# The inverse root of the tail's layer norms: logarithm and exponential on ScalarE in place of a square root there and a reciprocal on VectorE

## The chip, the cores and the metric

The program runs on one core of a Trainium2 chip. The metric is the device time of the program in microseconds (us), the median of several runs. TensorE does the matrix products, VectorE and GpSimd the elementwise work, ScalarE the functions (square, root, exponential, Gelu), each of which needs a table that a table load brings in; SyncE issues the DMAs.

## The reference

An audio sequence of 64 clips, 750 steps and 64 features goes through three state-space layers with halving of the sequence in between, which leaves 187 steps. Two residual blocks follow, each behind a layer norm without gain or offset:

```python
def _layernorm(x, axis=-1, eps=1e-05):
    m = jnp.mean(x, axis=axis, keepdims=True)
    v = jnp.var(x, axis=axis, keepdims=True)
    return (x - m) / jnp.sqrt(v + eps)
...
    h = _L0_tok_ref(x, ...)                      # three state-space layers
    h = h + _L0_attn_ref(_layernorm(h), ...)     # gelu projection and a GRU over the steps
    h = h + _L0_ffn_ref(_layernorm(h), ...)      # 8 experts, the best 2 of a router
```

## The kernel before, in words

`ssm` computes the state-space layers in loops over chunks of five steps; it is some 87% of the span. ScalarE asks there, at L440, for the table set `natural_log_exp_and_others` by name, and then uses Exp (L484, L511), Ln (L488), Copy, Abs and Relu.

`tail` does the rest, in this order: the first norm ("t"), the GRU, the second norm ("t2"), the router, the experts. The state is held transposed: 128 partitions are two clips' halves of 64 features, and the columns are tokens, in 12 groups of 512. Each engine has its own program, and semaphores tie them together; the order on an engine is the order written. Nothing between the stages overlaps but a little at the edges: the GRU starts when all groups of the first norm are scaled (`t_xn`), the second norm when the GRU's last state is added (`t_h4`), the router when all groups of the second norm are scaled.

For one group i of a norm: TensorE forms the mean over the features by a matmul with a matrix of 1/64 (L1072) into bank 2 or 3. VectorE subtracts it (L854, "centring") into xT. ScalarE squares (L976). TensorE forms the variance by a second such matmul (L1077) into bank 4 or 5. ScalarE takes the root with eps as bias (L983) into sd. VectorE forms the reciprocal (L860) in place and multiplies xT by it (L862, "scaling"). In the first norm there is work ahead of that: SyncE loads yl (L785), TensorE transposes it (L1065, four per group), and VectorE adds the skip term (L848).

Two buffers alternate (k = i mod 2) for banks, sq, sd and yl, and the programs are skewed. VectorE does per turn in the first norm skip(i+2), centring(i+1), reciprocal(i), scaling(i); in the second the same without the skip. ScalarE does root(i), then square(i+1). TensorE does mean(i+1), in the first norm transposes(i+3), then variance(i). The Square of group i+1 thus stands behind the root of group i on ScalarE, and the variance of group i+1 waits for it.

The GRU (L1021 to L1025 on ScalarE) uses Gelu (L1004), Tanh and Identity; the router one Exp (L1044); the experts Gelu (L1053). Table loads in the tail aren't in the source: they are placed automatically, and the profile puts each at the line of the activation it stands ahead of.

Of the kernel before, what the change touches and what calls it, by code (L numbers as in the profile page):

```python
# [7 lines left out]
ACT = mybir.ActivationFunctionType  # L8
# [628 lines left out]
def tail(nc, io):  # L637

    ctx = ExitStack()
    with ctx:  # L640
        def sb(name, shape, dt=FP32):
            return ctx.enter_context(nc.sbuf_tensor(name, shape, dt))

        def ps(name, shape):
            return ctx.enter_context(nc.psum_tensor(name, shape, FP32))

        def sem(name):
            return ctx.enter_context(nc.semaphore(name))
# [5 lines left out]
        sd = [sb(f"sd{k}", [128, GROUP]) for k in range(2)]  # L654
# [7 lines left out]
        eps = sb("eps", [128, 1])  # L662
# [36 lines left out]
        bank = [ps(f"bank{k}", [128, 512]) for k in range(8)]  # L699
# [11 lines left out]
        S = {n: sem(n) for n in names}  # L711
# [4 lines left out]
        def run2(eng, n, body, start=0):  # L716

            if start == 0:

                body(0, 0, 0)  # L720
                body(1, 1, 1)
                start = 2
            with eng.Fori(start // 2, n // 2) as j:
                for u in range(2):
                    body(j * 2 + u, u, start + u)
            if n % 2:
                body(n - 1, 0, n - 1)
# [11 lines left out]
        def wait(eng, s, value, least):  # L739
            if least > 0:  # L740
                eng.wait_ge(S[s], value)

        def cols(i, n=GROUP, off=0):
            return bass.ds(i * n + off, n)
# [82 lines left out]
        def _(dve):  # L827
# [28 lines left out]

            def scale(pre):
                def body(i, k, i0):
                    dve.wait_ge(S[pre + "_sd"], i + 1)
                    nc.vector.reciprocal(sd[k][:], sd[k][:]).then_inc(S[pre + "_rs"], 1)  # L860
                    dve.wait_ge(S[pre + "_rs"], i + 1)
                    nc.vector.tensor_tensor(xT[:, cols(i)], xT[:, cols(i)], sd[k][:], ALU.mult).then_inc(S[pre + "_xn"], 1)  # L862
                return body
# [103 lines left out]
        @block.scalar  # L967
        def _(act):
            act.wait_ge(S["t_c"], NC_)
            act.wait_ge(S["t_z"], 6)  # L970

            def square(pre):
                def body(i, k, i0):
                    act.wait_ge(S[pre + "_xc"], i + 1)
                    wait(act, pre + "_var", i - 1, i0 - 1)
                    nc.scalar.activation(sq[k][:], xT[:, cols(i)], ACT.Square).then_inc(S[pre + "_sq"], 1)  # L976
                return body

            def root(pre):
                def body(i, k, i0):  # L980
                    act.wait_ge(S[pre + "_var"], i + 1)
                    wait(act, pre + "_xn", i - 1, i0 - 1)
                    nc.scalar.activation(sd[k][:], bank[4 + k][:], ACT.Sqrt, bias=eps[:, 0:1]).then_inc(S[pre + "_sd"], 1)  # L983
                return body

            def norm(pre):
                square(pre)(0, 0, 0)

                def both(i, k, i0):
                    root(pre)(i, k, i0)  # L990
                    square(pre)(i + 1, 1 - k, i0 + 1)
                run2(act, NG - 1, both)
                root(pre)(NG - 1, (NG - 1) % 2, NG - 1)

            act.wait_ge(S["t_c"], NC_)
            norm("t")
            act.wait_ge(S["t_w"], 6)

            def gates(i, k, i0, piece):

                if piece < 2:
                    act.wait_ge(S["t_h1"], i * 2 + (piece + 1))
                    wait(act, "t_gxm", i * 4, i0 * 4)
                    nc.scalar.activation(hg[piece][:], bank[piece][:, 0:GN], ACT.Gelu, bias=b1[:, 0:1]).then_inc(S["t_gel"], 1)  # L1004
                else:
                    act.wait_ge(S["t_gxm"], i * 4 + (piece - 1))
                    wait(act, "t_rn", (i - 1) * GS, (i0 - 1) * GS)
                    b = piece % 2
                    rows, out, bias = (128, grz[k], brz) if piece < 4 else (HALF, gn[k], bn)
                    nc.scalar.activation(out[:, :, PAIRS * b:PAIRS * b + PAIRS], bank[4 + b][0:rows, 0:GN].rearrange("p (s n) -> p s n", s=GS),  # L1010
                                         ACT.Identity, bias=bias[:, 0:1]).then_inc(S["t_gx"], 1)

            for piece in range(PIECES):
                gates(0, 0, 0, piece)

            def gru(i, k, i0, more=True):
                for s in range(GS):
                    m = i * GS + s
                    g_ps = bank[2 + (s + k) % 2]
                    act.wait_ge(S["t_pg"], m + 1)  # L1020
                    nc.scalar.activation(rt[:], g_ps[0:HALF, 0:SEQS], ACT.Tanh, scale=0.5).then_inc(S["t_rz"], 1)  # L1021
                    wait(act, "t_nb", m, i0 * GS + s)
                    nc.scalar.activation(zt[:], g_ps[HALF:128, 0:SEQS], ACT.Tanh, scale=0.5).then_inc(S["t_gz"], 1)
                    act.wait_ge(S["t_rn"], m + 1)
                    nc.scalar.activation(nt[:], nt[:], ACT.Tanh).then_inc(S["t_nt"], 1)  # L1025
                    if more and s - 1 in PIECE_AT:
                        gates(i + 1, 1 - k, i0 + 1, PIECE_AT.index(s - 1))
                    if i0 > 0 and s in (2, 4):
                        state_out(i - 1, 1 - k, i0 - 1, s // 4)

            def state_out(i, k, i0, b):

                act.wait_ge(S["t_hs"], (i + 1) * GS)
                wait(act, "t_h4", i, i0)
                nc.scalar.activation(hx[HALF * b:HALF * b + HALF], hs[k][:, :, PAIRS * b:PAIRS * b + PAIRS], ACT.Copy, scale=0.5).then_inc(S["t_hc"], 1)  # L1035

            run2(act, GC - 1, gru)
            gru(GC - 1, 0, GC - 1, False)
            for b in range(2):
                state_out(GC - 1, 0, GC - 1, b)  # L1040

            norm("t2")
            act.wait_ge(S["t_lg"], 1)
            nc.scalar.activation(pr[:], pr[:], ACT.Exp).then_inc(S["t_ex"], 1)  # L1044

            def experts(i, k, i0):
                for b in range(2):
                    for m in range(4):
                        n = i * 8 + (b * 4 + m)
                        act.wait_ge(S["t_e1"], n + 1)  # L1050
                        if m == 0:
                            wait(act, "t_ps", (i * 2 + (b - 1)) * TILES, (i0 * 2 + b - 1) * TILES)
                        nc.scalar.activation(he[b][:, m, :], bank[m % 2][:], ACT.Gelu, bias=eb1[:, m:m + 1]).then_inc(S["t_eg"], 1)  # L1053
            run2(act, NG, experts)
# [208 lines left out]
```

## Time and profile before

| | us |
|---|---|
| median of 3 runs | 7481.47 (7478.56 to 7483.15) |
| the profiled execution | 7476.97 |
| its span, first to last instruction | 7475.2 |
| VectorE busy | 5816.2 (78%) |
| ScalarE busy | 4772.8 (64%) |
| TensorE busy | 5906.9 (79%) |
| GpSimd busy | 6177.2 (83%) |

The shares are means over stages of very different kinds. The tail begins at about 6475 us; its first norm lies between 6505 and 6575, its second between 7143 and 7205.3.

### The profile page before, as it was taken

The numbers are of one execution on the slowest core, as the hardware profiler recorded it, in microseconds if no ns is written. First come the engines' busy times: TensorE is split into PE (matmuls) and PEld (weight loads), VectorE is DVE, ScalarE is ACT, GpSimd is POOL, SyncE is SP. The second block draws the span as 40 slices with busy tenths as digits, with TensorE's granted clock in tenths as the row PEclk, the third lists the DMA queues.
The fourth block names the chain that finished last, engine by engine and source line by source line (L and its number), as shares of the span: only waits on it lengthen the run. The fifth ranks groups of instructions, "written<-read, shape, count | busy, mean of one in ns | idle before, by whom it ended". The sixth has DMA issues, their size and how long they took to land. (4 is left out here: it accounts for less than half of the span.)

```text
span 7475.2 us, 168062 instructions
## 1 busy us (share of the span) xinstructions
PE 5906.9 (79%) x49521; PEld 3507.4 (47%) x49521; DVE 5816.2 (78%) x7479; ACT 4772.8 (64%) x11257; POOL 6177.2 (83%) x2676
## 2 busy tenths in 40 slices
PE   5777787787777787788777777777878777589979
PEld 3444444444444444444444444444444444356645
DVE  5888888888888888888888888888888888643368
ACT  5767676676776776777666666666767677333322
POOL 6999999999999999999999999999999999500000
PEclk9999999999999999999989899998999899855569
DMA  3222222222222222222333333333333333200000
GB/s 91 56 55 55 55 54 55 56 55 54 54 55 55 55 56 54 55 54 55 76 65 66 64 65 66 66 66 66 68 78 67 66 67 68 61 2 0 0 2 16
DMA packets 1410997, 406.15 MB, mean 54 GB/s; under 512 B 1219953, under 2 KB 1346116, under 8 KB 1409365
## 3 DMA queue, kind: packets, MB, share of 16 engines
q1 hardware_dynamic: 1410133, 395.07, 23.4%
q8 instruction: 488, 8.00, 0.5%
q14 instruction: 376, 3.08, 0.1%
HBM read 273.33 MB, written 121.48 MB: 53 GB/s over the span
## 5 line engine op out<-in xcount | busy, mean ns | idle before, releaser
L341 POOL TENSOR_TENSOR h<-h 128x1024 f32<-128x1024 f32 x2624 | 6123.8, 2379 | 263.8 <-DVE h L398 225.8
L511 ACT ACTIVATE h<-psD 128x480 f32<-128x480 f32 (+1 forms) x6312 | 3481.8, 592 | 1511.7 <-PE psD L602 1428.2
L398 DVE TENSOR_TENSOR h<-h,psX 128x1024 f32<-128x1024 f32 x2630 | 3199.5, 1220 | 1047.5 <-POOL h L341 682.1
L602 PE MATMUL psD<-row,al 128*128 128x160 bf16 x16832 | 2007.2, 242 | 747.4 <-ACT h L511 606.3
L602 PEld LDWEIGHTS psD<-row,al 128*128 128x128 bf16 x16832 | 1324.4, 101 | 1388.4 <-ACT h L511 1095.1
L614 PE MATMUL psC<-h,cz 128*32 128x320 f32 x16832 | 1653.2, 467 | 7.4 <-DVE h L398 4.0
L394 DVE TENSOR_TENSOR psX<-psX,bt 128x1024 f32<-128x1024 f32 x1315 | 1610.3, 1225 | 18.8 <-PE psX L544 17.7
L544 PE MATMUL psX<-rdx,sel 128*128 128x256 bf16 x5260 | 869.8, 289 | 557.3 <-DVE h L398 417.6
L544 PEld LDWEIGHTS psX<-rdx,sel 128*128 128x128 bf16 x5260 | 417.2, 99 | 1241.2 <-issue 739.4
L541 PE MATMUL psX<-ua,ub 128*128 128x256 bf16 x5260 | 877.8, 291 | 49.7 <-DVE h L398 35.9
L541 PEld LDWEIGHTS psX<-ua,ub 128*128 128x128 bf16 x5260 | 599.5, 151 | 503.0 <-DVE h L398 236.9
L816 POOL TENSOR_TENSOR hT<-hx,hT 128x352 f32 (+1 forms) x17 | 15.7, 924 | 652.4 <-ACT hx L1035 652.4
L519 ACT ACTIVATE ysb<-psC 128x320 f32<-128x320 f32 x1052 | 461.3, 439 | 61.2 <-PE psC L614 26.2
L614 PEld LDWEIGHTS psC<-h,cz 128*32 128x32 f32 x16832 | 339.2, 110 | 306.7 <-issue 43.7
L886 DVE SCALAR_TENSOR_TENSOR nt<-rt,bank 64x64 f32<-64x64 f32 x187 | 39.9, 213 | 333.1 <-PE bank L1139 333.1
L823 POOL TENSOR_TENSOR hcp<-hT,xnT 128x512 f32 (+1 forms) x12 | 15.2, 1270 | 274.9 <-PE bank L1175 261.8
L453 ACT ACTIVATE xin<-xin 128x160 f32<-128x160 f32 x113 | 38.1, 337 | 316.0 <-DVE xin L413 252.5
L1021 ACT ACTIVATE rt<-bank 64x64 f32<-64x64 f32 x187 | 40.7, 218 | 260.8 <-PE bank L1138 260.8
L571 PE MATMUL psS<-xin,wbd 128*128 128x160 f32 x526 | 167.1, 409 | 28.1 <-DMA xin<-xT_in 24.4
L479 ACT ACTIVATE zt<-psS,bd,wdt 128x160 f32<-128x160 f32 x263 | 127.4, 485 | 88.9 <-PE psS L572 87.7
L471 ACT ACTIVATE cz<-psS 64x160 f32<-64x160 f32 x526 | 172.2, 327 | 14.7 <-PE psS L560 3.6
L560 PE MATMUL psS<-xin,wbd 128*128 128x160 f32 x526 | 178.0, 433 | 4.3 <-DVE xin L413 2.8
(135 smaller groups left out, 4434.1 us busy)
## 6 DMA issues: line engine op xcount, KB each, us to landing
ub<-ubd SPq DMA_DIRECT2D x526, 90.0 KB
ua<-uad SPq DMA_DIRECT2D x2104, 22.5 KB
row<-ud SPq DMA_DIRECT2D x263, 157.5 KB
row<-ud SPq DMA_DIRECT2D x263, 135.0 KB
ud<-d SPq DMA_DIRECT2D x526, 60.0 KB, 1.9
y<-ysb SPq DMA_DIRECT2D x1315, 16.0 KB, 2.5
yld<-y SPq DMA_DIRECT2D x450, 40.0 KB
row<-ud SPq DMA_DIRECT2D x263, 67.5 KB
```

Source lines behind the costliest of these rows:

```text
L341: nc.gpsimd.tensor_tensor(now, now, before, ALU.mult).then_inc(S["s_u"], 1)
L394: nc.vector.tensor_tensor(spread, spread, b_t, ALU.mult).then_inc(S["s_m"], 1)
L398: nc.vector.tensor_tensor(now, now, new, ALU.add).then_inc(S["s_h"], 1)
L471: nc.scalar.activation(cz[kc][h, :, 0:3:2, 8 * b:8 * b + T].rearrange("p (x a) h t -> p x a h t", a=2), psS[h, zone].rearrange("p (x t a h ...
L511: nc.scalar.activation(hb[ke][:, :, :, :, e0:e0 + ne].rearrange("p a t x e -> p (a t x) e"), psD[i % 2][:, 0:ne * COLS].rearrange("p (e c) ...
L519: nc.scalar.activation(ysb[:, g, :], psC[:, 0:T * HALF], ACT.Copy).then_inc(S["s_ev"], 1)
L541: last = nc.tensor.matmul(out, ub[k][:, :, :, g].rearrange("p b n -> p (b n)"), ua[k][:, :, g, :], start=True, stop=True)
L544: last = nc.tensor.matmul(psX[:, s % 2, j // 2, 256 * (j % 2):256 * (j % 2) + 256], sel[:, j, :], one, start=True, stop=True)
L560: nc.tensor.matmul(psS[:, zone], wbd[:, C_ + ls[1] % 2, :], xin[k][:], start=True, stop=True).then_inc(S["s_cp"], 1)
L571: nc.tensor.matmul(psS[:, zone], wbd[:, Z, :], xin[kx][:], start=True, stop=True)
L602: last = nc.tensor.matmul(psD[i % 2][:, v * COLS:(v + 1) * COLS], al[:, 16 * q + j + v, :], row[k][:, j + v, :], start=True, stop=True)
L614: last = nc.tensor.matmul(psC[32 * j:32 * j + 32, 0:T * HALF], czv[:, 4 * g + j, 16 * h:16 * h + 32], hb[k][:, 2 * g + j // 2, :, 2 * (j % ...
```

## The change

In both norms, per group, the square root on ScalarE and the reciprocal on VectorE go. ScalarE takes the natural logarithm of variance plus eps into sd, waits for its own result, and forms the exponential of -0.5 times it in place, which is the inverse root. VectorE's scaling waits for that. The semaphore `sd`, which also tells TensorE that the variance's bank is free, is now raised by the logarithm, and `rs` by the exponential.

```diff
             def scale(pre):
                 def body(i, k, i0):
-                    dve.wait_ge(S[pre + "_sd"], i + 1)
-                    nc.vector.reciprocal(sd[k][:], sd[k][:]).then_inc(S[pre + "_rs"], 1)
                     dve.wait_ge(S[pre + "_rs"], i + 1)
                     nc.vector.tensor_tensor(xT[:, cols(i)], xT[:, cols(i)], sd[k][:], ALU.mult).then_inc(S[pre + "_xn"], 1)
                 return body
...
                 def body(i, k, i0):
                     act.wait_ge(S[pre + "_var"], i + 1)
                     wait(act, pre + "_xn", i - 1, i0 - 1)
-                    nc.scalar.activation(sd[k][:], bank[4 + k][:], ACT.Sqrt, bias=eps[:, 0:1]).then_inc(S[pre + "_sd"], 1)
+                    nc.scalar.activation(sd[k][:], bank[4 + k][:], ACT.Ln, bias=eps[:, 0:1]).then_inc(S[pre + "_sd"], 1)
+                    act.wait_ge(S[pre + "_sd"], i + 1)
+                    nc.scalar.activation(sd[k][:], sd[k][:], ACT.Exp, scale=-0.5).then_inc(S[pre + "_rs"], 1)
                 return body
```

## Rows read from the trace of the kernel before

**Rows 1.** The page, part 4: the chain's share of the span by line.

```profile
PE bank L1138 2%; PE bank L1175 1%; PE bank L1118 1%; DVE sd L860 1%; PE bank L1160 1%; PE bank L1139 1%; PE bank L1135 1%; PE bank L1110 1%; PE bank L1136 1%; PE bank L1173 0%; ACT nt L1025 0%; DVE nt L888 0%; PE bank L1153 0%; DVE nt L886 0%; SPq L752 0%
```

**Rows 2.** The chain in order of time, first norm: start, us, what.

```profile
6529.29 3.27 DVE sd L860
6533.26 0.68 DVE hT L848
6534.54 3.27 DVE sd L860
```

**Rows 3.** Busy us (instructions) by stretch: first norm, GRU, second norm, experts.

```profile
core 0: us, PE busy (x) PEld busy (x) DVE busy (x) ACT busy (x) POOL busy (x), PEclk, DMA share, GB/s
...
6505.00:6575.00 70.00, 41.71 (x98) 18.13 (x99) 63.07 (x48) 16.98 (x25) 0.00 (x0) 0.77 0.14 40
...
6600.00:7143.00 543.00, 486.96 (x1626) 331.59 (x1626) 180.99 (x905) 190.93 (x666) 14.78 (x16) 0.50 0.00 0
7143.00:7205.00 62.00, 32.37 (x48) 10.16 (x48) 54.84 (x37) 19.24 (x28) 3.46 (x3) 0.75 0.00 0
...
7250.00:7475.00 225.00, 217.35 (x1068) 127.10 (x1068) 186.06 (x287) 61.23 (x89) 12.70 (x10) 0.97 0.05 14
```

**Rows 4.** Timeline of a steady group of the first norm: start, us, instruction.

```profile
6529.21 3.35 DVE L860 RECIPROCAL sd<-sd 128x512 f32<-128x512 f32 x1
...
6529.81 0.60 PE L1065 MATMUL bank<-tident,yl 128*128 128x128 f32 x4
6530.24 1.06 PE L1077 MATMUL bank<-sq,ones 128*128 128x512 f32 x2
...
6532.59 0.69 DVE L862 TENSOR_TENSOR xnT<-xnT,sd 128x512 f32 x1
6533.20 0.74 DVE L848 SCALAR_TENSOR_TENSOR hT<-hT,tdsk,bank 128x512 f32 x1
...
6534.08 2.07 PE L1072 MATMUL bank<-hT,ones 128*128 x2 [2.78 <-DVE hT L848]
6534.45 3.35 DVE L860 RECIPROCAL sd<-sd 128x512 f32<-128x512 f32 x1
...
6535.95 1.06 PE L1065 MATMUL bank<-tident,yl 128*128 128x128 f32 x4
```

**Rows 5.** Timeline of the first norm's start and last scaling.

```profile
6512.63 0.69 ACT L983 ACTIVATE sd<-bank,eps 128x512 f32<-128x512 f32 x1 [0.21 <-PE bank L1077]
6513.22 0.62 ACT L976 ACTIVATE sq<-xnT 128x512 f32<-128x512 f32 x1
...
6515.06 0.69 ACT L983 ACTIVATE sd<-bank,eps 128x512 f32<-128x512 f32 x1 [1.22 <-PE bank L1077]
...
6572.98 0.69 DVE L862 TENSOR_TENSOR xnT<-xnT,sd 128x512 f32<-128x512 f32 x1
```

**Rows 6.** Timeline of the second norm's start and end.

```profile
7148.08 0.63 ACT L976 ACTIVATE sq<-xnT 128x512 f32<-128x512 f32 x1 [3.96 <-DVE xnT L854]
...
7148.73 1.28 ACT L983 ACT_TABLE_LOAD   x1
...
7150.02 0.69 ACT L983 ACTIVATE sd<-bank,eps 128x512 f32<-128x512 f32 x1
...
7197.29 0.63 ACT L976 ACTIVATE sq<-xnT 128x512 f32<-128x512 f32 x1 [1.96 <-DVE xnT L854]
...
7200.08 0.69 ACT L983 ACTIVATE sd<-bank,eps 128x512 f32<-128x512 f32 x1 [2.16 <-PE bank L1077]
...
7200.79 1.28 ACT L1044 ACT_TABLE_LOAD   x1
...
7204.54 0.69 DVE L862 TENSOR_TENSOR xnT<-xnT,sd 128x512 f32<-128x512 f32 x1
```

**Rows 7.** Instructions of L440, L488 (by source line) and L1004's load (timeline).

```profile
L440 ACT ACT_TABLE_LOAD  x1: 1283/1283/1283, 0.8 to 0.8; - x1
...
L488 ACT ACTIVATE psS<-zt x263: 301/322/346, 27.0 to 6398.0; 128x160 f32<-128x160 f32 x132
...
6575.37 1.28 ACT L1004 ACT_TABLE_LOAD   x1 [7.11 <-PE bank L1110]
```

**Rows 8.** DMA issues: line, count, KB each, median us to landing.

```profile
yl<-y SPq DMA_DIRECT2D x11, 256.0 KB, 2.8
```

## The prediction, made before the changed kernel ran

> **What bounds the kernel now.** I read the page first: its chain by line gives the reciprocal of the layer norms, DVE sd L860, 1% of a span of 7475.2 us [rows 1]. So the change works in a corner: the two norms of the tail, twelve groups of 512 columns each. The chain in order of time says what sets a group there: one reciprocal after another, 5.25 us apart [rows 2]. The table by stretches tells how full the engines are: in both norms VectorE is busy about nine tenths, ScalarE a quarter to a third, and TensorE had a mean granted clock of 0.77 and 0.75, that is part of the time at 2.4 and part at 1.2 GHz [rows 3]. The timeline of one steady group shows why VectorE is the bound [rows 4]: reciprocal 3.35 us, then scaling 0.03 us behind it, then the skip of the group two ahead, the centring of the next (in the gap before the following reciprocal), and the next reciprocal starts 5.24 us after the first. Of that only 3.38 us is the reciprocal; the other 1.86 us are work that stays.
>
> **What is removed.** 24 reciprocals of 3.35 us and one of VectorE's two waits per group. With them gone VectorE needs 1.86 us per group and stops being the bound; the question is which chain comes next.
>
> **What is added on ScalarE.** The Ln takes the Sqrt's place, with the same operands (bank, eps), so I cost it at the Sqrt's 0.69 us [rows 5]. The Exp reads and writes the tile sd with a constant scale and no eps: nearest is the Square of the same shape, 0.62 us [rows 5]. It waits for the Ln's own semaphore; the nearest such pair is reciprocal and scaling on VectorE, 0.03 us apart [rows 4]. Behind the Exp on ScalarE stands the next group's Square, and the variance matmul waits for that. So Square, variance matmul, Ln, Exp, next Square form a loop through two engines, which comes next as a bound:
> Square to root 1.84 us (6513.22 to 6515.06), the matmul at full clock in it [rows 5]; Ln to Exp 0.69 + 0.03 = 0.72; Exp to Square 0.62 less an overlap of 0.10 (the Square at 6513.22 starts before the Sqrt of 6512.63 has ended [rows 5]), rounded up to 0.53. Together 3.09 us. VectorE's 1.86 us fit in. So does TensorE at full clock: transposes 0.60, a variance matmul 1.06, a mean of the same shape about 1.06, 2.7 us [rows 4]. At half clock it doesn't: 1.06 + 2.07 for the mean [rows 4] and as much for the variance, 5.20 us. The loads of yl land 2.8 us after issue and run two groups ahead [rows 8], so they hold a step of 3.09 us.
>
> **Table loads.** This is where a price may hide. A load takes 1.28 us, starts 0.02 us behind the Square before it, and the Sqrt follows at once: 7148.73 to 7150.02 [rows 6]. In the kernel before each function that lacks its table gets one automatically, and none is repeated inside a norm. In the recurrence before the tail one load, at L440, serves Exp and 263 Ln [rows 7], but there the code names the joint set by hand. Two consequences, norm by norm:
>
> First norm. The named set is still in force, and Square, Ln and Exp all run from it, as in the recurrence. No load; the one of before goes, at no gain, since it ran while the first variance was still being computed. The first Ln stands where the first Sqrt did, 6512.63; eleven steps and a last Ln, Exp and scaling (0.72 + 0.62 + 0.03 + 0.69 = 2.06) follow. At full clock it ends at 6512.63 + 33.99 + 2.06 = 6548.7; before the last scaling ended at 6573.67 [rows 5]: -25.0 us. At half clock throughout, 5.20 x 11, -1.8. The clock before was full in about 54% of the stage (0.77); that share would give a step of 1 / (0.54/3.09 + 0.46/5.20) = 3.80 and -17.2. TensorE will now be busier, and in the dense experts the clock was 0.97; but in the recurrent stage it was 0.50 with TensorE busy nine tenths too [rows 3], so busy time alone decides nothing. The norm's matmuls are of the experts' wide kind, so I take 80% at full clock: step 3.36, **-22 us**, bounds -25 and -17.
>
> Second norm. Gelu's table is in force, loaded at L1004 [rows 7], so the first Ln needs a load. Which set it brings no row shows. Ends: the joint one, 1 load for the norm; or one without Exp, so that Ln and Exp turn each other out, 24 loads. The automatic loads each stand ahead of the one function that lacked its table, and the author named the joint set where he wanted it; nothing names it here. I take 24. A step is then Square to Ln 1.94, the Ln's load running beside the matmul as at 7148.73 (root waiting on the instruction behind the load); Ln to load 0.71 (7200.08 to 7200.79); load to Exp 1.29; Exp to Square 0.53: 4.47 us [rows 6]. End 7150.02 + 11 x 4.47 + 3.34 = 7202.5, against 7205.23 before [rows 6]: -2.7 us. In a half-clock group the matmul outlasts the load, 2.79 us from Square to root (7197.29 to 7200.08 [rows 6]), 0.85 more; half of the eleven so, by the clock of 0.75, and it is +2.0. I take the middle, **-0.5 us**. The gain of the second norm is thus spent on loads. The load that stood ahead of the router's Exp (7200.79) goes too, for nothing: it ended (7202.07) before the last scaling began (7204.54), and the router's work comes behind that. The Gelu load after it stays.
>
> Sum: -22 - 0.5, about -22.5 us on the profiled execution's 7476.97 us (span 7475.2 and 1.8 around it). That execution lies 4.5 us below the median of the runs, 7481.47, so I put the forecast at 7481.5 - 22.5 = **7459 us**. What the recurrent stage and the experts meet in clock after either norm may shift some us; 0.2% (15 us) is about what can be told from no change.
>
> One rule speaks against the change. The trace's loads show 1.28 us, with 0.02 and 0.01 us at their ends [rows 6]. The Trainium skill ("ScalarE: Activation LUTs", What ACT_TABLE_LOAD costs) puts a switch at about 2.66 us, a drain of 1.38 us included; by its figure 24 switches would cost an estimated 33 us more and the sum would be about +11 us.
>
> **Rivals.**
> (a) One load in the second norm. Both norms then run at the short loop: 7150.02 + 11 x 3.26 + 2.06 = 7187.9, -17 us (3.26 by the same clock share; half clock is 2.07 + 2.07 a group). In all -39 us, 7442. For it: the set exists and serves both [rows 7]. Against: nobody asks for it in the tail. 13%. The Trainium skill (same page, Table sets: the hidden batching unit) says that ln followed by exp takes one load because a joint set has both; by that rule this is the case.
> (b) Loads stand behind the waits, as L1004's did: it started only when the matmul 7.1 us later had ended, 6575.4 [rows 7]. Then the Ln's load is not beside the matmul: step 1.84 + 1.29 + 0.71 + 1.29 + 0.53 = 5.66, second norm +11.6, in all -10, 7471. Against: at L983 the load ran ahead of the wait [rows 6]. 8%.
> (c) Both norms switch, 24 loads each, beside the matmul: the first gains only -8.5 (11 x 4.47 + 3.34 from 6512.63) to +0.8 (0.85 more a group), about -4; in all -4.5, 7477, no change. Against: the set of L440 outlived three loops [rows 7]. 6%.
> (d) Slower: both norms switch and each Ln's load stands behind its wait. Place: ScalarE between variance and Ln. It decides once a step passes 5.24 us in the first norm. At 5.66 the first norm gives 6513.92 + 62.3 + 3.3 = 6579.5, +6, the second +11.6: +17.5, 7499. 5%.
> (e) A switch costs double its row where two tables keep turning each other out, which no row has: 24 x 1.28 = 31 us more, +8, 7490. Against: both loads of [rows 6] are 1.28 us whatever stood before. 3%.
>
> **Numbers.** 65% for the forecast, whose own range is -30 to -15 us, 7451 to 7467; the rest as given. The range takes in (a) and (b) and leaves out (c) to (e) with some slips of clock: 7440 to 7474. Faster by over 0.2%: nearly all of the forecast's 65% and (a), 0.74. Slower: (d) and a slip of (e), 0.06. Within 0.2%: (b), (c) and the forecast's thin edge, 0.20.
>
> **What would show it.** First norm: no table load at all, steps near 3.1 us, each Square waiting for ScalarE itself rather than for VectorE's centring, the Ln waiting for TensorE; last scaling about 22 us earlier. Second norm: two loads a group, 1.28 us each, one beside the variance matmul and one bare between Ln and Exp; its length nearly unchanged. VectorE 80 us less busy, ScalarE about 15 us more from the Exps and 27 from the loads. Wrong it would be made by the set that the second norm loads, by a clock that stays at half in the first, or by an Ln dearer than the Sqrt.

## The result, and the profile after

| | us |
|---|---|
| before, median of 22 runs | 7486.1 |
| changed, median of 22 runs | 7471.5 |
| ratio | 0.9979, interval 0.9972 to 0.9985 |
| forecast | 7459, range 7440 to 7474 |

The change saves 0.21%, about 16 us (11 to 21 by the interval). The forecast was 22.5 us: the direction and the range held, the size was some 7 us too large, and one step behind it missed by more than that.

The two profiled executions can't be compared by their spans, 7475.2 and 7472.6 us. The recurrence, where both kernels are the same, took 9.8 us longer in the second: the tail's first instruction on GpSimd starts at 6475.2 in the one and at 6485.0 in the other. So I read stage by stage, with borders that each trace gives: first centring to last scaling of the first norm, from there to the first centring of the second norm (the GRU), the second norm, the rest. The four stretches before; the columns are those of [rows 3] (length, busy us and instructions of TensorE, its weight loads, VectorE, ScalarE, GpSimd, TensorE's granted clock, where 1.00 is 2.4 GHz throughout and 0.50 is 1.2 GHz, DMA):

```profile
6509.69:6573.67 63.98, 36.49 (x86) 15.22 (x86) 61.57 (x46) 16.98 (x25) 0.00 (x0) 0.79 0.12 34
6573.67:7147.36 573.69, 511.67 (x1703) 346.77 (x1704) 187.08 (x937) 202.68 (x698) 15.70 (x17) 0.51 0.00 0
7147.36:7205.23 57.87, 30.18 (x46) 9.01 (x45) 54.99 (x36) 18.25 (x26) 2.53 (x2) 0.77 0.00 0
7205.23:7475.20 269.97, 251.12 (x1200) 153.46 (x1200) 208.26 (x315) 68.06 (x98) 12.70 (x10) 0.91 0.04 12
```

The same four of the changed kernel:

```profile
6519.48:6559.15 39.67, 28.39 (x86) 11.95 (x86) 22.32 (x34) 22.15 (x36) 0.00 (x0) 0.97 0.19 55
6559.15:7133.97 574.82, 513.50 (x1703) 347.93 (x1704) 186.81 (x937) 202.52 (x698) 15.72 (x17) 0.50 0.00 0
7133.97:7202.65 68.68, 39.18 (x46) 11.63 (x45) 15.65 (x24) 52.93 (x60) 2.53 (x2) 0.62 0.00 0
7202.65:7472.60 269.95, 251.02 (x1200) 153.36 (x1200) 208.38 (x315) 68.09 (x98) 12.74 (x10) 0.92 0.04 12
```

First norm 63.98 to 39.67, **-24.3 us**; GRU +1.1; second norm 57.87 to 68.68, **+10.8 us**; the rest 0. Together -12.4 us, within the interval. One norm gained, and the other gave nearly half of that back. In both VectorE was relieved by some 39 us (61.57 to 22.32, 54.99 to 15.65), so its load doesn't tell them apart; ScalarE's does: 22 us busy in the one, 53 in the other.

The first norm's timeline, one group, answers to [rows 4]:

```profile
6530.18 0.61 ACT L974 ACTIVATE sq<-xnT 128x512 f32 x1
...
6530.85 1.12 PE L1077 MATMUL bank<-sq,ones 128*128 128x512 f32 x2 [0.72 <-ACT sq L974]
...
6532.01 0.69 ACT L981 ACTIVATE sd<-bank,eps 128x512 f32<-128x512 f32 x1 [1.22 <-PE bank L1077]
6532.73 0.63 ACT L983 ACTIVATE sd<-sd 128x512 f32<-128x512 f32 x1
...
6533.27 0.61 ACT L974 ACTIVATE sq<-xnT 128x512 f32 x1
6533.39 0.69 DVE L860 TENSOR_TENSOR xnT<-xnT,sd 128x512 f32 x1 [1.02 <-ACT sd L983]
```

Square, variance, Ln, Exp and the next Square run one behind the other, 3.09 us from Square to Square (6530.18 to 6533.27; 3.24 in some groups), with no load among them. VectorE's scaling now waits for the Exp. Every wait in the loop but the Square's is seen: the matmul waits for the Square, the Ln for the matmul; the Square stands directly behind the Exp.

The second norm, two groups, answers to [rows 6]:

```profile
7144.78 0.61 ACT L974 ACTIVATE sq<-xnT 128x512 f32<-128x512 f32 x1
...
7145.52 2.07 PE L1077 MATMUL bank<-sq,ones 128*128 128x512 f32 x2 [1.61 <-ACT sq L974]
...
7147.69 1.28 ACT L981 ACT_TABLE_LOAD   x1 [2.30 <-PE bank L1077]
7148.99 0.69 ACT L981 ACTIVATE sd<-bank,eps 128x512 f32<-128x512 f32 x1
7149.69 1.28 ACT L983 ACT_TABLE_LOAD   x1
7150.99 0.63 ACT L983 ACTIVATE sd<-sd 128x512 f32<-128x512 f32 x1
7151.52 0.61 ACT L974 ACTIVATE sq<-xnT 128x512 f32 x1
...
7152.15 1.28 ACT L981 ACT_TABLE_LOAD   x1
7152.19 2.07 PE L1077 MATMUL bank<-sq,ones 128*128 128x512 f32 x2 [2.89 <-ACT sq L974]
...
7154.30 0.69 ACT L981 ACTIVATE sd<-bank,eps 128x512 f32<-128x512 f32 x1 [0.86 <-PE bank L1077]
```

Two loads a group, as forecast, but not both groups alike. In the second the Ln's load runs beside the variance (7152.15, the matmul from 7152.19), as at L983 in [rows 6]. In the first ScalarE sits idle for 2.30 us until the variance is done and only then loads: 4.21 us from Square to Ln in place of 2.78. And the variance takes 2.07 us in both, which is half clock. The instructions of the two lines, and ScalarE's waits in the second norm (total, times, longest):

```profile
L981 ACT ACT_TABLE_LOAD  x12: 1283/1283/1283, 7135.3 to 7197.2; - x12
...
L983 ACT ACT_TABLE_LOAD  x12: 1283/1283/1283, 7138.2 to 7200.0; - x12
```

```profile
ACT L981 <- PE bank L1077: 8.3, 4, 2.3
```

All 24 lie in the second norm, and four loads (groups 2, 4, 6, 8) stood behind the variance.

### The profile page after: what moved, and what is told of

Read it like the earlier page. It is cut to its first block and busy times, and to the rows that moved or that the text cites. A ratio compares the mean times of both kernels' runs of the same rounds, so it can differ in the third digit from the quotient of the medians.

```text
span 7472.6 us, 168083 instructions
## 1 busy us (share of the span) xinstructions
PE 5909.6 (79%) x49521; PEld 3506.0 (47%) x49521; DVE 5738.2 (77%) x7455; ACT 4814.2 (64%) x11302; POOL 6180.3 (83%) x2676
## 5 line engine op out<-in xcount | busy, mean ns | idle before, releaser
L884 DVE SCALAR_TENSOR_TENSOR nt<-rt,bank 64x64 f32<-64x64 f32 x187 | 39.8, 213 | 334.9 <-PE bank L1139 334.9
## 6 DMA issues: line engine op xcount, KB each, us to landing
ua<-uad SPq DMA_DIRECT2D x2104, 22.5 KB
```

## The experiments

The theory after the result: the first norm's gain is VectorE's reciprocal; the second norm loses by the loads, by four of them standing behind the wait, and by TensorE's half clock. The rivals were that the loop through ScalarE is itself the price, that the second norm's length is only the clock it finds, and that something else than VectorE's load made the first norm shorter. Stage lengths below are first centring to last scaling, as in the table rows above.

**e1, the joint set.**

```diff
+            act.preload_act_table_set("natural_log_exp_and_others")
             norm("t2")
```

> The changed kernel, with the joint table set asked for by name ahead of the second norm, so that this norm needs one load in place of 24. Theory (the loads cost the second norm its gain): no load between Ln and Exp; from the first centring to the last scaling, 68.7 us in the changed kernel and 57.9 before, it takes 41 us if TensorE's clock is full and some 50 us if half; in all about -42 to -33 us against the kernel before, ratio 0.9945 to 0.9955. Rival (the loop through ScalarE and the variance matmul at half clock is the price, the loads lie beside it): the norm stays above 60 us and the ratio at 0.998.

Ratio 0.9942 (0.9928 to 0.9956), first and second norm:

```profile
6507.03:6546.56 39.53, 28.36 (x86) 11.73 (x86) 22.31 (x34) 22.16 (x36) 0.00 (x0) 0.97 0.19 55
...
7120.20:7160.33 40.13, 24.42 (x46) 7.58 (x45) 15.65 (x24) 22.14 (x36) 2.53 (x2) 0.93 0.00 0
```

One line takes 28.5 us from the second norm, and its length is then that of the first. The loop through ScalarE isn't the price; the loads and what goes with them are. This version is better than both kernels, by 43 us against before.

**e2 and e3, one norm each.** In e2 the second norm keeps root and reciprocal, in e3 the first; the edit is the same with the names exchanged:

```diff
                 def body(i, k, i0):
+                    if pre == "t2":
+                        dve.wait_ge(S[pre + "_sd"], i + 1)
+                        nc.vector.reciprocal(sd[k][:], sd[k][:]).then_inc(S[pre + "_rs"], 1)
                     dve.wait_ge(S[pre + "_rs"], i + 1)
...
+                    if pre == "t2":
+                        nc.scalar.activation(sd[k][:], bank[4 + k][:], ACT.Sqrt, bias=eps[:, 0:1]).then_inc(S[pre + "_sd"], 1)
+                        return
                     nc.scalar.activation(sd[k][:], bank[4 + k][:], ACT.Ln, bias=eps[:, 0:1]).then_inc(S[pre + "_sd"], 1)
```

> Ln and Exp in the first norm alone; the second keeps root and reciprocal. Theory: the first norm ends 24.5 us earlier after its first root than before, the second is as before (57.9 us): about -24 us, ratio 0.9968, better than the change by the 11 us that its second norm loses. Rival (the second norm does not lose, the 11 us are that execution's clock): ratio as the change's, 0.9979.

> Ln and Exp in the second norm alone; the first keeps root and reciprocal. Theory: 24 table loads in the second norm, 68 to 69 us from first centring to last scaling against 57.9, the whole about +11 us, ratio 1.0014. By the forecast's own step (-0.5 us for this norm, all loads beside the variance, half the groups at half clock) the ratio is 1.000. Rival (what the second norm lost comes from how the first norm and the GRU leave TensorE's clock): about 58 us.

e2: ratio 0.9972 (0.9961 to 0.9984). Its first norm, and its second with root and reciprocal:

```profile
6505.57:6545.33 39.76, 28.62 (x86) 12.06 (x86) 22.31 (x34) 22.15 (x36) 0.00 (x0) 0.97 0.19 56
7120.20:7179.52 59.32, 31.86 (x46) 9.36 (x45) 55.17 (x36) 18.25 (x26) 2.54 (x2) 0.73 0.00 0
```

e3: ratio 1.001 (1.0001 to 1.0019), the second norm:

```profile
7147.56:7215.60 68.04, 37.33 (x46) 11.16 (x45) 15.72 (x24) 52.93 (x60) 2.54 (x2) 0.68 0.00 0
```

The two norms are independent: 39.8 us and 68.0 us alone, 39.7 and 68.7 together. The loss stands without any change in the first norm, so it doesn't come from what that leaves behind. The ratio of e2 isn't clear of the change's own (0.9972 to 0.9985); the stages say it: its second norm is 9.4 us shorter than the changed kernel's. At 59.32 it is 1.5 us longer than before's 57.87 with the same instructions, which is how far a norm here varies with the clock (0.73 and 0.77).

**e4, the second wait moved.** The root waited for the variance and for the scaling two groups back. The second wait goes ahead of the Square:

```diff
                 def body(i, k, i0):
+                    wait(act, pre + "_xn", i - 1, i0 - 1)
                     act.wait_ge(S[pre + "_xc"], i + 1)
...
                     act.wait_ge(S[pre + "_var"], i + 1)
-                    wait(act, pre + "_xn", i - 1, i0 - 1)
```

> The changed kernel with the wait for the scaling two groups back taken from the root and set ahead of the Square before it, so that the root waits for the variance alone. Theory: the four loads of the second norm that stood behind the variance (groups 2, 4, 6, 8) run beside it like the other eight, each worth 1.3 to 1.4 us: the norm takes 63 us in place of 68.7, the whole about -19 us against before, ratio 0.9975. Rival (the place of a load depends on the loop's registers and not on the second wait): four loads stay behind the variance and the norm takes 68 to 69 us.

Ratio 0.9965 (0.9951 to 0.9979), the second norm and two of its groups on ScalarE:

```profile
7124.00:7183.43 59.43, 32.65 (x46) 9.45 (x45) 15.64 (x24) 52.93 (x60) 2.53 (x2) 0.73 0.00 0
```

```profile
7135.46 1.28 ACT L981 ACT_TABLE_LOAD   x1
7136.75 0.69 ACT L981 ACTIVATE sd<-bank,eps 128x512 f32<-128x512 f32 x1
7137.46 1.28 ACT L983 ACT_TABLE_LOAD   x1
7138.75 0.63 ACT L983 ACTIVATE sd<-sd 128x512 f32<-128x512 f32 x1
7139.29 0.61 ACT L975 ACTIVATE sq<-xnT 128x512 f32 x1
7139.92 1.28 ACT L981 ACT_TABLE_LOAD   x1
7141.21 0.69 ACT L981 ACTIVATE sd<-bank,eps 128x512 f32<-128x512 f32 x1
```

No load waits any more, and at full clock the step is 4.46 us, Ln to Ln: the 4.47 of the forecast. So the second wait was needed to put four loads behind the variance. It isn't enough by itself: the roots of groups 3, 5, 7, 9, 10 and 11 wait twice too in the changed kernel, and their loads ran beside the variance (7152.15 above is group 3). The four that stood behind it, groups 2, 4, 6 and 8, are each the first of the two roots in the loop's body; why that matters no run here shows. The norm fell by 9.3 us where 5.7 were expected; the granted clock rose with it, 0.62 to 0.73, which the expectation had not counted.

**e5, a filler for the clock.**

```diff
                 nc.tensor.matmul(bank[4 + k][:], ones[:], sq[k][:], start=True, stop=True).then_inc(S[pre + "_var"], 1)
+                if pre == "t2":
+                    nc.tensor.matmul(bank[0][:], ones[:], hT[:, 0:GROUP], start=True, stop=True)
```

> The changed kernel with one matmul more per group in the second norm, behind the variance, into a bank nobody reads (added work, no result of it used). Theory: half of what the second norm lost beyond the forecast is TensorE's half clock (granted 0.62); with the filler TensorE is busy some 70% of a step of 4.5 us, as in the joint-set kernel's second norm (granted 0.93), so the clock stays near 2.4 GHz, the variance fits beside its load again and the norm takes 60 to 62 us in place of 68.7. Rival (the clock there is set by what the GRU left, or the filler itself delays the next variance): 68 us or more.

One run, second norm, and what the loads of the Ln waited for in it:

```profile
7137.44:7198.56 61.12, 35.42 (x70) 12.30 (x69) 15.65 (x24) 52.93 (x60) 2.53 (x2) 0.96 0.00 0
```

```profile
ACT L981 <- PE bank L1077: 5.4, 4, 1.4
```

With twelve more matmuls the clock is 0.96 and the norm 7.6 us shorter, while four loads still stand behind the variance. So the 7.6 us are the share of the half clock. The same second norm took 66.6 to 68.7 us in the profiles of the changed kernel, e3, e6 and e7; against the shortest of them that share is 5.5 us.

**e6, a reciprocal kept on VectorE.**

```diff
+                    if pre == "t":
+                        nc.vector.reciprocal(spare[:], hT[:, cols(i)]).then_inc(S["t_sp"], 1)
+                        dve.wait_ge(S["t_sp"], i + 1)
                     dve.wait_ge(S[pre + "_rs"], i + 1)
```

> The changed kernel with a reciprocal of a spare tile added on VectorE in each group of the first norm, ahead of the scaling (added work, its result unused). Theory (VectorE's 5.24 us per group were the bound): the step returns to 5.2 us and the first norm, 39.7 us from first centring to last scaling in the changed kernel and 64.0 before, takes 61 to 63 us. Rival (the gain came from something else than VectorE's load, for instance the wait between the two engines): it stays near 40 to 50 us.

One run, the first norm and the reciprocals of two groups:

```profile
6516.65:6578.98 62.33, 35.87 (x86) 14.43 (x86) 61.45 (x46) 23.14 (x36) 0.00 (x0) 0.80 0.12 35
```

```profile
6539.84 3.35 DVE L861 RECIPROCAL spare<-hT 128x512 f32 x1
...
6545.18 3.34 DVE L861 RECIPROCAL spare<-hT 128x512 f32 x1
```

With Ln and Exp in place and no load among them, a reciprocal that nobody needs brings the step back to 5.34 us here and the norm to within 2 us of before. So VectorE's 3.35 us per group are what held the first norm. Of them some 2 us per group came back as time (24.3 us in twelve groups), as the loop through ScalarE holds the step from 3.09 us on.

**e7, both norms switch tables.**

```diff
+            act.preload_act_table_set("gelu_and_others")
             norm("t")
```

> The changed kernel with Gelu's table set asked for ahead of the first norm, so that Ln and Exp turn each other's tables out there as well, 24 loads more. Theory: a step of 4.47 us at full clock, four groups with the load behind the variance (1.3 to 1.4 us each) and part of the time at half clock: the first norm takes 60 to 65 us in place of 39.7, its whole gain of 24 us gone. Rival (loads in the first norm lie beside the transposes and the mean, so that they cost less): 45 to 55 us.

One run, the first norm:

```profile
6514.26:6579.29 65.03, 37.52 (x86) 15.24 (x86) 22.32 (x34) 52.94 (x60) 0.00 (x0) 0.76 0.12 34
```

65.0 us, at the upper end of the expectation: 1 us longer than with the reciprocal. The gain of the first norm hung on the table set that the recurrence happened to leave in force.

**e8, the Square between Ln and Exp**, on e1:

```diff
                     root(pre)(i, k, i0)
                     square(pre)(i + 1, 1 - k, i0 + 1)
+                    power(pre)(i, k, i0)
```

(`power` is the Exp with its wait, taken out of `root`.)

> The joint-set kernel with ScalarE's order changed: the Square of the next group stands between Ln and Exp instead of behind the Exp. Theory (the loop Square, variance, Ln, Exp, Square of 3.1 us sets both norms): the Exp leaves the loop, a step is Square to Ln 1.84 and Ln to Square 0.6, about 2.45 us in the second norm, and TensorE's 2.7 us in the first; the norms take 35 and 33 us in place of 39.5 and 40.1, ratio to before about 0.993. Rival (the Exp comes late for the scaling, and VectorE or the clock takes over): no better than the joint-set kernel's 0.9942.

Ratio 0.9938 (0.9925 to 0.9952), both norms, and what the Square and the scaling (L860) waited for in the first (total, times, longest):

```profile
6528.82:6568.54 39.72, 28.11 (x86) 11.79 (x86) 22.32 (x34) 22.01 (x36) 0.00 (x0) 0.97 0.19 55
...
7142.25:7175.55 33.30, 23.49 (x46) 7.39 (x45) 15.65 (x24) 21.60 (x36) 2.54 (x2) 0.96 0.00 0
```

```profile
ACT sq L974 <- DVE xnT L854: 46.4, 10, 40.3
...
DVE xnT L860 <- ACT sd L987: 17.1, 12, 2.4
```

The second norm came as expected, 33.3 us; the first did not move. There the Square waits for VectorE's centring ten times. One of these, 40.3 of the 46.4 us, is the wait for the tail to begin; the other nine lie inside the norm. The centring stands behind the scaling in VectorE's program, and the scaling waits for the Exp, so the loop was closed again through VectorE.

**e9, the centring further ahead**, on e8: VectorE does skip(i+3) and centring(i+2) ahead of scaling(i), in both norms.

```diff
+            skip(2, 0, 2)
+            center("t")(1, 1, 1)
             def norm(i, k, i0):
-                skip(i + 2, k, i0 + 2)
-                center("t")(i + 1, 1 - k, i0 + 1)
+                skip(i + 3, 1 - k, i0 + 3)
+                center("t")(i + 2, k, i0 + 2)
                 scale("t")(i, k, i0)
```

> The kernel with the Square between Ln and Exp, and VectorE's centring (and skip) one group further ahead of the scaling, in both norms. Theory (in the first norm the Square then waited for VectorE's centring, which stands behind the scaling and so behind the Exp): the Exp leaves that loop too, the first norm takes 35 to 36 us in place of 39.7, bound by TensorE's 2.7 us per group, the second 31 to 33 in place of 33.3; ratio to before 0.9925 to 0.9935. Rival (the loads of yl or TensorE hold the first norm's step at 3.2 us): the first norm stays at 39 to 40 us.

Ratio 0.9925 (0.9912 to 0.9939), the best version run, about 56 us:

```profile
6517.30:6549.71 32.41, 27.56 (x86) 12.73 (x86) 23.23 (x34) 20.92 (x36) 0.00 (x0) 0.97 0.23 67
...
7124.72:7156.60 31.88, 23.39 (x46) 7.38 (x45) 16.56 (x24) 20.91 (x36) 2.55 (x2) 0.98 0.00 1
```

The first norm fell by 7.3 us, more than the 4 expected: TensorE's own need had been put at 2.7 us a group. A group's matmuls overlap a little: in the steady part variance, mean and transposes take 1.12, 1.02 and 0.60 us, 2.74 in sum, but the variances start 2.50 us apart (6526.71 and 6529.21). TensorE stood busy 27.6 of the 32.4 us.

## Why the prediction came out as it did

**The bound and the next loop: right.** The reciprocal set the first norm (e6), and Square, variance, Ln, Exp took its place at 3.09 to 3.24 us a step. Ln cost 0.69 us and Exp 0.63, the durations taken from Sqrt and Square.

**The first norm: right, a little small.** No load, -24.3 us for -22. The clock was 0.97 and not the 80% share taken at full clock, so the outcome lies at the full-clock bound of -25.

**The loads of the second norm: the number right, the place wrong for four.** 24 loads came, two a group, the end that was chosen. The Trainium skill ("ScalarE: Activation LUTs", Table sets: the hidden batching unit) gives one load for ln followed by exp. The second norm of the changed kernel doesn't agree with that; the first norm, where the joint set was in force, had no load, and e1, which asked for the set, had one. All 24 loads took 1.283 us, and e4's step of 4.46 us, with two of them in it, has gaps of 0.01 to 0.02 us at their ends. The Trainium skill ("ScalarE: Activation LUTs", What ACT_TABLE_LOAD costs) puts a switch at about 2.66 us, a drain of 1.38 us included; the trace has no room for the drain.

**The step that failed** is the second norm's "-0.5 us", which came out as +10.8. It took every Ln's load to run beside the variance, from one load at L983. And by taking the middle of -2.7 and +2.0 it put 2.2 us on the half clock, about a quarter of the groups, though the clock of 0.75 that it read stood for half. By the runs the sum is: 4.47 us a step gives 55.2 us for the norm (2.7 to the first Ln, 11 steps, 3.3 at the end), 2.7 less than before, as forecast; four loads behind the variance at 1.3 us, +5.3, which e5 bears out with 61.1 us at a clock of 0.96; and 7.6 us from e5 to the changed kernel's 68.7 at a granted clock of 0.62.

Rival (b) had the mechanism of the first part, from L1004, for all groups and at 8%. That its 7471 us are the measured 7471.5 is luck: it has twelve loads behind the variance at full clock, where the runs show four and a clock at half for most of the norm. The stated range held because it was drawn to take in (b). Of the forecast's own range, -30 to -15 us or 7451 to 7467, the measured change of some 16 us lies at the edge and the time lies outside, as the median before came out 4.6 us higher in 22 runs than in the first three.

What I had not asked is what L983's first instance and L1004 differ in: the root of group 0 waits for one semaphore, Gelu's first activation at L1004 for two (`t_w` and `t_h1`), and from group 2 on the root waits for two as well. By e4 that second wait is one condition; what else it takes stays open, as six of these ten roots had their load beside the variance. The clock was a share carried over from before. In the changed kernel the same 46 matmuls lie in 68.7 us in place of 57.9, and the clock stayed at half for most of the norm. In e5 only TensorE got more work and the clock rose to 0.96; in e4 only a wait was moved, and it rose to 0.73 with the shorter step. So clock and step length move together here, and what sets the clock was not separated further.

**The gain of the second norm** that the rival (a) put at 17 us is there: 17.7 us in e1 (57.87 to 40.13).

## What to carry to other kernels

When a function is replaced by two, ask first which table set is in force where it runs, and name the joint set in the code; one line was worth 28 us here, more than the change. Price a table load by where it stands against the waits of the instruction behind it, and look at instructions with as many waits as the one in the loop, not at the first of its kind alone. When a bound is taken away, follow the dependence that comes next through every engine before moving work out of it: e8 opened one loop and met the other.

## What the runs showed that was not expected

- The recurrence, the same code in all kernels, ended within 6471 and 6494 us over the profiled executions of these runs. That is more than the change is worth, so stage lengths out of the traces told the kernels apart better than the times.
- VectorE's reciprocal of 128x512 float32 takes 3.35 us where a product of the same shape takes 0.69; on ScalarE Ln and Exp together take 1.32.
- The second norm with switching tables ran at granted clocks of 0.62, 0.68, 0.68 and 0.70 (68.7, 68.0, 66.6 and 66.7 us; the changed kernel, e3, e6, e7). It ran at 0.96 with a filler matmul, and at 0.93 to 0.98 with the shorter steps of e1, e8 and e9.
